# A transformer layer on 8 cores: projection closed by halves, openers moved up, the last layer norm in quarters, one product on another engine

**Profile.** How to read it: one execution, slowest core, us unless ns; L and a number is a source line. 1 busy time by engine, 2 the same in 40 slices (tenths; PEclk the granted TensorE clock), 3 DMA queues, 4 the chain that set the end, 5 groups by cost and what they waited for, 6 DMA issues and landing times.

```text
span 306.9 us, 2937 instructions; the slowest of 8 cores (299.5 to 306.9 us)
## 1 busy us (share of the span) xinstructions
PE 259.9 (85%) x1070; PEld 191.9 (63%) x1070; DVE 219.9 (72%) x200; ACT 203.4 (66%) x210; POOL 21.9 (7%) x35
## 2 busy tenths in 40 slices
PE   0007996627989999999999999999999999997994
PEld 0004442216858888878888788887885756655773
DVE  2342642589877787597955989659896799979991
ACT  2455842248657698579764796647967587869751
POOL 8300000075000000000000000000000000000210
PEclk9999999966876888888888888888888999997988
DMA  7999999889999999999999999999999999999801
GB/s 193 291 345 340 345 342 335 268 252 334 322 343 343 342 350 333 356 335 341 345 336 317 344 326 356 319 336 337 342 338 346 332 320 284 313 347 340 318 1 34
DMA packets 14646, 95.45 MB, mean 311 GB/s; under 512 B 1816, under 2 KB 1832, under 8 KB 4136
## 3 DMA queue, kind: packets, MB, share of 16 engines
q1 hardware_dynamic: 14416, 95.23, 93.1%
q10 hardware_dynamic: 152, 0.02, 0.1%
q0 software_dynamic: 64, 0.01, 0.0%
HBM read 95.00 MB, written 0.26 MB: 310 GB/s over the span
## 4 chain that ended last, share of the span: by engine, by line
PE 68%; DMA 18%; DVE 7%; ACT 4%; issue 1%; SPq 1%
PE ps L892 24%; PE ps L925 21%; DMA raw<-ctx_pieces 18%; PE ps L899 12%; DVE w L650 3%; ACT w L372 2%; PE ps L907 2%; DVE xn L595 2%; PE ps L987 1%; PE ps L873 1%; PE ps L975 1%; PE ps L859 1%; PE ps L1048 1%; PE ps L964 1%; ACT ctx_space L353 1%
## 5 line engine op out<-in xcount | busy, mean ns | idle before, releaser
L650 DVE TENSOR_TENSOR w<-raw,w 128x2048 fp32r<-128x2048 f32 (+1 forms) x72 | 157.1, 2200 | 27.7 <-ACT w L372 27.3
L372 ACT ACTIVATE w<-raw 128x2048 fp32r<-128x2048 f32 (+1 forms) x72 | 130.2, 1838 | 9.0 <-DMA raw<-qkv_pieces 7.1
L892 PE MATMUL ps<-w,xT 128*128 128x512 f32 x256 | 73.9, 438 | 0.0
L892 PEld LDWEIGHTS ps<-w,xT 128*128 128x128 f32 x256 | 55.1, 219 | 10.3
L925 PE MATMUL ps<-w,xT 128*128 128x512 f32 x192 | 55.4, 445 | 3.1 <-DVE w L650 2.8
L925 PEld LDWEIGHTS ps<-w,xT 128*128 128x128 f32 x192 | 40.5, 219 | 13.5 <-DVE w L650 5.2
L899 PE MATMUL ps<-w,xT 128*128 128x512 f32 x128 | 38.9, 432 | 0.0
L353 ACT ACTIVATE ctx_space<-raw,quant,inv_s 128x2048 uint8<-128x2048 f32 x8 | 16.8, 2094 | 25.1 <-DMA raw<-ctx_pieces 22.3
L899 PEld LDWEIGHTS ps<-w,xT 128*128 128x128 f32 x128 | 27.8, 218 | 5.6
L925 PE MATMUL ps<-w,att 128*128 128x512 f32 x96 | 24.6, 409 | 0.0
L925 PEld LDWEIGHTS ps<-w,att 128*128 128x128 f32 x96 | 18.7, 198 | 7.4 <-issue 2.8
(11 more groups left out here) (134 smaller groups left out, 225.9 us busy)
## 6 DMA issues: line engine op xcount, KB each, us to landing
raw<-qkv_pieces SPq DMA_DIRECT2D x48, 1024.0 KB, 15.4
raw<-ctx_pieces SPq DMA_DIRECT2D x15, 1024.0 KB, 17.8
raw<-ow_pieces SPq DMA_DIRECT2D x12, 1024.0 KB, 9.2
raw<-base_pieces SPq DMA_DIRECT2D x6, 1024.0 KB, 9.2
raw<-ow_pieces SPq DMA_DIRECT2D x8, 512.0 KB, 10.3
raw<-base_pieces SPq DMA_DIRECT2D x4, 512.0 KB, 7.7
raw<-aw_pieces SPq DMA_DIRECT2D x2, 544.0 KB, 6.4
x<-x_in SPq DMA_DIRECT2D x1, 1024.0 KB, 6.4
```

Of the source, the lines that this page charges most:

```text
L372: act.activation(w[:, i % SLOTS, 0, part], raw[:, slot, part], ACT.Copy).then_inc(w_hi_ready, 1)
L650: dve.tensor_tensor(w[:, i % SLOTS, 1, part], raw[:, slot, part], w[:, i % SLOTS, 0, part].bitcast(fp32), ALU.subtract).then_inc(w_ready, 1)
L892: pe.matmul(rows, lhs(j * KP + k, part), w[:, slot, 0, columns(k)], start=opens and j == 0 and k == 0 and part == 0, stop=False)
```

**Starting point.**

| What | Value |
|---|---|
| Time, median of 3 | 308.23 us (307.72 to 309.03) |
| Profiled execution, its own time | 308.72 us |
| Its span on the slowest core, core 4 | 306.9 us |
| TensorE, VectorE, ScalarE, GpSimd busy | 85%, 72%, 66%, 7% |
| Chain that ended last: TensorE, DMA, VectorE, ScalarE | 68%, 18%, 7%, 4% |
| Memory read | 95.00 MB, 310 GB/s over the span |

**Reference program.**

```python
# per batch: x is 128 x 2048, ctx is 2048 x 2048
x = x + fake_quant_int(layernorm(x)) @ fake_quant_int(ctx)
x = x + attention(layernorm(x), qkvw, qkvb) @ ow + ob          # 32 heads of 64
z = layernorm(x)
probs = softmax(z @ w_router.T)                                # 8 experts
topk_probs, topk_idx = top_k(probs, 2); topk_probs /= topk_probs.sum(-1)
combine = sum over the two of topk_probs * one_hot(topk_idx)
h  = einsum('nd,erd->ner', z, A)                               # rank 16 per expert
hw = h * combine[:, :, None]
x = x + z @ w_base.T + b_base + einsum('ner,eor->no', hw, B) * 2.0
```

**Change tried.**

- The last "o" piece has a routine of its own: high products of the first half, fold, low products of the first half, then high and low of the second half. Before, the high products of both halves came first, then the fold, then the low ones.
- Both base banks are opened ahead of the transposes of the normalised rows; before, the second was opened behind them.
- Normalise, transposes, high copies and low subtractions of the last layer norm go in four quarters and not in two halves, each quarter in a bank of its own. The high copies stand, in ScalarE's program, ahead of the split of piece `first_b`'s second half (before: behind the split of piece `first_b + 1`); the low ones stand ahead of VectorE's split of that half.
- The product of `h` with the routing weights goes from GpSimd to VectorE.

```diff
-            pool.wait_ge(h_ready, 1)
-            pool.wait_ge(combine_ready, 1)
-            h_down = h.rearrange("p (e r) -> p e r", e=EXPERTS)
-            pool.tensor_tensor(h_down, h_down, combine[:, :].unsqueeze(2).broadcast_to([NQ, EXPERTS, RANK]), ALU.mult)\
-                .then_inc(hw_ready, 1)
...
             def own_high(i):
                 act.wait_ge(xn_turned, 4 + i + 1)
-                act.activation(own3[:, 8 * i:8 * i + 8, 0, :],
-                               ps[:, TURN + i, :].rearrange("p (k t) -> p k t", k=8), ACT.Copy)\
+                act.activation(own3[:, 4 * i:4 * i + 4, 0, :],
+                               ps[:, TURN + i, 0:4 * NQ].rearrange("p (k t) -> p k t", k=4), ACT.Copy)\
                    .then_inc(xT_hi_ready, 1)
...
                     ln_root(3)
                     store_x2(CH - 1)
-                if i == first_b + 1:
-                    for n in range(2):
+                    for n in range(CH):
                         own_high(n)
                 if i == first_b + 3:
                     store_h_parts()
...
                     dve.wait_ge(x2_ready, CH)
-                    for n in range(2):
-                        normalise(slice(n * D // 2, (n + 1) * D // 2), slice(0, NQ)).then_inc(own_normalised, 1)
-                if i == first_b:
-                    for n in range(2):
+                    for n in range(CH):
+                        normalise(columns(n), slice(0, NQ)).then_inc(own_normalised, 1)
+                    for n in range(CH):
                         own_low(n)
...
                     dve.tensor_tensor(combine[:, :], combine[:, :], one_hot[:, :], ALU.add).then_inc(combine_ready, 1)
+                    dve.wait_ge(combine_ready, 1)
+                    dve.wait_ge(h_ready, 1)
+                    h_down = h.rearrange("p (e r) -> p e r", e=EXPERTS)
+                    dve.tensor_tensor(h_down, h_down, combine[:, :].unsqueeze(2).broadcast_to([NQ, EXPERTS, RANK]),
+                                      ALU.mult).then_inc(hw_ready, 1)
...
+            def close_x2():
+                i, (_, c, j) = first_b - 1, ORDER[first_b - 1]
+                rows = ps[0:NQ, X2_BANK[c], :]
+                for n, (steps, hi_ready, ready) in enumerate(halves(i)):
+                    pe.wait_ge(*hi_ready)
+                    for k in steps:
+                        for part in range(2):
+                            pe.matmul(rows, att[:, j * KP + k, part, :], w[:, i % SLOTS, 0, columns(k)],
+                                      start=False, stop=False)
+                    if not n:
+                        fold_o(c)
+                    pe.wait_ge(*ready)
+                    for k in steps:
+                        ins = pe.matmul(rows, att[:, j * KP + k, 0, :], w[:, i % SLOTS, 1, columns(k)],
+                                        start=False, stop=k == KP - 1)
+                ins.then_inc(w_used, 1)
...
                 if i == first_b:
                     open_b(0)
-                    for n in range(2):
+                    open_b(1)
+                    for n in range(CH):
                         pe.wait_ge(own_normalised, n + 1)
-                        for t in range(8):
-                            kt = 8 * n + t
+                        for t in range(4):
+                            kt = 4 * n + t
                             ins = pe.transpose(ps[:, TURN + n, t * NQ:(t + 1) * NQ], xn[0:NQ, kt * P:(kt + 1) * P],
                                                ident[0:NQ, 0:NQ])
                         ins.then_inc(xn_turned, 1)
-                    open_b(1)
                     pe.wait_ge(extra_ready, EXTRAS)
                     for kt in range(KT):
-                        pe.wait_ge(xT_ready, 5 + kt // 8)
+                        pe.wait_ge(xT_ready, 5 + kt // 4)
...
+                    elif c == CH - 1:
+                        close_x2()
                     else:
                         three_products(i, lambda kt, part: att[:, kt, part, :], ps[0:NQ, X2_BANK[c], :], opens=False,
```

More of the change, by code:

```diff
@@ L633, in own_low @@
                 dve.wait_ge(xT_hi_ready, 4 + i + 1)
-                dve.tensor_tensor(own3[:, 8 * i:8 * i + 8, 1, :],
-                                  ps[:, TURN + i, :].rearrange("p (k t) -> p k t", k=8),
-                                  own3[:, 8 * i:8 * i + 8, 0, :].bitcast(fp32), ALU.subtract).then_inc(xT_ready, 1)
+                dve.tensor_tensor(own3[:, 4 * i:4 * i + 4, 1, :],
+                                  ps[:, TURN + i, 0:4 * NQ].rearrange("p (k t) -> p k t", k=4),
+                                  own3[:, 4 * i:4 * i + 4, 0, :].bitcast(fp32), ALU.subtract).then_inc(xT_ready, 1)
             def split_first_half(i):
```

**Effect.** The kernel now needs 0.88% more time.

| | Before | After |
|---|---|---|
| Median of 4 runs | 307.98 us (305.65 to 309.03) | 310.84 us (310.57 to 311.06) |
| After / before | | 1.0088 (95%: 1.0050 to 1.0125) |
| Profiled execution, its span | 308.72 us, 306.9 us on core 4 | 310.83 us, 309.0 us on core 2 |

Executions in which one die ran over 1% longer than the other at a lower granted clock are left out of every ratio, and the profile of the kernel before is such a one, with 0.81 on cores 4 to 7 for much of it.

A forecast was written before the change was run, and what follows sets the result against it. It took the chain over TensorE, layer-norm steps and ScalarE's copies as the bound, with ScalarE's order deciding. Its terms summed to +0.5 to +3.7 us, likeliest +1.8, giving 310.0 us, between 307.6 and 312.0.

The forecast's parts named there:

- The time of the fold: Ahead of the base-weight loop: copies ahead of all four ScalarE splits put the store near 286.4 us, the fold near 286.9.
- Its two delays: At the fold of the LoRA parts: 1.7 us late on core 4, only some 0.5 us on core 1.
- The clock: Ahead of the fold: a new TensorE gap of 2 to 3 us may drop the clock, costing another 0 to 2 us.
- A delay goes into the time whole: Behind the fold TensorE runs without gaps to the end, so a delay of the fold enters the time nearly whole.
- Parts that were given nothing: Halved close of the last projection piece and routing product leaving GpSimd: no gain expected, as nothing waited there.
- The halved close: Last attention output projection piece: closing it half by half moves no work and TensorE had no wait there; given nothing.
- "Nobody waited": Routing product leaving GpSimd: nobody waited for it there.
- The other side: Around LoRA: the filled gap keeps the clock up and hides the store's delay, saving 2 us: 306.2 us.

**Why the prediction was right, and which term was too small.**

It forecast 310.0 us, slower; measured were 310.84 us, 2.86 us more than before. Below, the "last moments" are VectorE's statistics of the last bank, from whose start times are counted, and the "fold" is TensorE's first product on the stored LoRA result.

**The main cause** is the order of ScalarE's program. The change put the four quarter copies of the normalised tokens ahead of all four weight splits, so ScalarE idled while the layer norm ran, and the store of the LoRA result came behind 6.45 us of splits; TensorE waited 2.4 to 4.0 us for it. With that store alone moved ahead of the last two splits the changed kernel took 307.16 us instead of 310.84 (0.9962 of before, interval 0.9942 to 0.9983); with only ScalarE's copies and VectorE's subtractions put back to their old places 307.59 us (0.9986, 0.9963 to 1.0009); with only the new places of both put into the kernel before, that rose from 307.93 to 309.71 us (1.0062, 1.0038 to 1.0085). The first of the three left VectorE's order as it was and took the loss away, so VectorE's new order is not its cause. The Trainium skill, page "TensorE: Matmul & The Clock Gate", section "Architectural detail: the array is 16× 32×32, not 1× 128×128", states that the queues of ScalarE and VectorE are strictly first in, first out. The trace agrees: the LoRA product was over at 281.6 us, and its store began at 286.06, right behind the last split.

- **The time of the fold.** The prediction added up the copies and splits on core 4 to a fold near 286.9 us, which is 11.9 us behind the last moments. Measured: 11.83 to 11.90 us on all eight cores. Its two delays, 1.7 us on core 4 and 0.5 us on core 1, were measured as 1.73 and 0.45 us; on cores 0, 3 and 7 the delay was 0.36 to 0.43 us, on core 2 1.09, on core 6 2.3.
- **The clock.** It foresaw that a new wait of TensorE ahead of the fold, 2 to 3 us, would bring on a fall of the granted clock, and gave that 0 to 2 us in a sum whose likeliest value was 1.8. This is the mis-sized term. The wait was 2.4 to 4.0 us, the clock fell to 0.50 in it or behind it on every core, and the 32 products behind the fold took 8.9 to 10.0 us instead of the 7.55 of cores at full clock; from fold to end it was 18.1 to 19.5 us. Five cores had taken 16.56 to 16.59 before, and these took 1.6 to 2.9 us more, while their fold came only 0.36 to 1.1 us later: there the clock cost more than the late fold itself. That the forecast still came within 0.84 us is in part luck, as on four of these cores the late fold cost less than the 0.5 to 1.7 us that the sum gave it. With the wait filled by products that nobody uses, the fold came at the same 11.86 us on two cores and the rest took 16.6 us; the whole kernel took 311.8 us then, because the clock went to 0.81 on four other cores and the added products came too late on some, so the split of the loss rests on the cores and not on that time.
- **A delay goes into the time whole.** The prediction took TensorE to run without gaps behind the fold, so that a late fold is a late end. That held: at clock 1.00 the stretch from fold to end took 16.55 to 16.66 us for folds from 10.4 to 12.9 us behind the last moments. It does not hold for a gain: with the store moved ahead of two splits the fold came at 8.25 us and the rest took 18.8.
- **A cost that had been hidden.** Before, on seven cores a spell of 0.50 lay on the LoRA product or part of it. On core 1 that product was over at 284.34 us, and ScalarE's split ahead of the store, which had waited 1.01 us for its weights, only at 284.51. Start, length, engine, line, operation there:

```profile
279.87 4.47 PE L1048 MATMUL ps<-aw,xT 128*128 128x272 f32 x16
282.60 1.91 ACT L372 ACTIVATE w<-raw 128x2048 fp32r<-128x2048 f32 x1 [1.01 <-DMA raw<-base_pieces]
284.42 0.38 ACT L422 ACTIVATE work<-ps 128x272 f32<-128x272 f32 x1
285.20 0.68 PE L880 MATMUL ps<-work,ctx_space 128*64 128x136 f32 x4
```

The store was over at 284.80 and the fold began at 285.20, so an earlier end of that product could have brought the fold forward by 0.4 us at most: the lower clock cost little there. With the openers moved up and the quarters, TensorE's wait for the normalised rows fell from 2.4 to 1.24 us, and the LoRA product started 4.7 us behind the last moments instead of 6.0 to 6.2. With the store late, that only made the wait ahead of the fold longer. Whether this is why the whole change costs more (1.0088) than its order alone (1.0062) stays open: the intervals overlap.
- **Parts that were given nothing.** The halved close: on core 1 from its first product to the last moments 4.41 us, before 4.10, with a wait of 0.23 us for the store that the fold of the projection needs; on core 0 4.32 against 4.43. "Nobody waited" for the routing product on GpSimd was true of seven cores; on core 6 it took 4.51 us, and TensorE waited 1.68 us for it. On VectorE it took 0.28 us on core 2, the slowest, and no core shows a wait for it. With the copies and subtractions back in their old places, these parts together change nothing that can be measured (0.9986, interval 0.9963 to 1.0009).
- **The other side** (an earlier LoRA product keeps its clock up and hides the store's delay, 306.2 us) happened in its first half on four cores, 0, 2, 6 and 7, where that product ran at 1.00; before, only core 6 had that. The store's delay was not hidden: those cores waited 3.97 us.

**What to carry to other kernels.**

An engine off the critical path still has an order: before moving a small step ahead of bulk work on it, list what the bulk work had been filling and what stands behind it, and add up the queue to the next step that somebody waits for. Where a helper engine must do an urgent small step, move the small step (here the store: 0.9962 of the time before, instead of 1.0088) or leave the bulk in the waits (0.9986); both together were not run. And an earlier start on the main engine gains nothing ahead of a wait that another engine's queue sets: here it made that wait longer, and waits of 2.4 to 4.0 us cost TensorE its clock on the dense work behind them.

**What the runs showed of the hardware.**

- What a spell of granted clock 0.50 costs depends on the work that it falls on. On core 1 before, it lay on the LoRA product and cost the fold 0.4 us at most; after the change all eight cores had one that reached behind the fold, where 32 products took 8.9 to 10.0 us instead of 7.55. It did not come with every wait: with the order of the copies and subtractions alone changed in the kernel before, TensorE waited 0.9 to 2.14 us ahead of the fold on six cores and no 0.50 followed, and 3.34 and 3.35 us on two, where it did. The Trainium skill, page "TensorE: Matmul & The Clock Gate", section "Loop structure matters more than you think", warns that matmuls run cold behind long waits for DMA; the trace agrees for a wait for ScalarE, with 0.50 from 288 to 292 us behind a wait of 3.97 us.
- A granted clock of 0.81 came on whole dies in the middle of the kernel and on pairs of cores at its end. Between 160 and 240 us it stood on cores 4 to 7 in the kernel before, with 1.00 on cores 0 to 3; in the four runs with one part altered it stood on all eight cores, and in the changed kernel on none. Behind the fold it came on cores 4 and 5 in the kernel before; 0, 1, 6 and 7 with the wait filled by unused products; 2, 3, 6 and 7 with the store moved ahead of two splits; 2 and 3 with only the order changed in the kernel before. The same page, section "🔬 Part 1: The HAM clock gate (the "warmup" mystery)", tells of a peak-current limiter that takes a whole die to 13/16 of the clock. The height agrees (0.81), and so does the whole die in the middle; the end does not, since with the wait filled cores 0 and 1 ran at 0.81 there while 2 and 3 of their die stayed at 1.00. What sets it off at the end stays open.
